# Layer norm means gathered inside the loops ahead, a value product moved into the attention loop, and other places for logits and weight casts

## What was changed

The statistics of a tile (`bn_stats`, `bn_aggr`) are taken on DVE in the recurrence, in the causal attention and in the single-head attention, each behind the loop's own add, into `k.stat` and `k.mean`. The three boundaries behind these take one root and one reciprocal for all tiles and only norm and split. The `wv` product, its add and its bias wait move from the boundary into the single-head attention's loop. The router's logits are made in the boundary instead of the routing block. The casts of the first expert weights (4 slots in the first mixture, 3 in place of 5 in the second) run in the boundary's late steps instead of ahead of the router's choice; the second mixture's other 14 casts are spread over 12 shared tiles. The first part of the weights is fetched by GpSimd's queue instead of SyncE's. In all boundaries the copy of turned tiles on ACT comes one step later, and boundaries without a product of their own have four PSUM buffers for turned tiles in place of two.

```diff
 def boundary(k, b):
-    PB, TB = 0, 2
+    PB, TB, AHEAD = (0, 2, 2) if b.produce else (0, 0, 4)
...
-        mean = k.sb(f"ln{e}_mean", [P, NT, 2], ctx=ctx)
+        mean = b.mean or k.sb(f"ln{e}_mean", [P, NT, 2], ctx=ctx)
...
+        if b.prefetch:
+            @block.gpsimd
+            def _(pool):
+                b.prefetch(pool)
...
             def turn(t):
                 pe.wait_ge(k.l_low.sem, k.l_low.at(t + 1))
-                pe.wait_ge(k.l_turned.sem, k.l_turned.at(t - 1))
-                out = ps[:, TB + t % 2, 0:D].bitcast(F16)
+                pe.wait_ge(k.l_turned.sem, k.l_turned.at(t - AHEAD + 1))
+                out = ps[:, TB + t % AHEAD, 0:D].bitcast(F16)
...
+            def root_all():
+                act.activation(sd[:, :], mean[:, :, 1], ACT.Sqrt, bias=k.eps[:, 0:1], scale=1 / NS ** 2).then_inc(k.l_std.sem, 1)
...
-                if s < H:
+                if s == 0 and b.mean:
+                    root_all()
+                elif s < H and not b.mean:
                     root(s)
...
-                if 0 < s <= H:
-                    turned(2 * s - 2)
-                    turned(2 * s - 1)
+                if 1 < s <= H + 1:
+                    turned(2 * s - 4)
+                    turned(2 * s - 3)
+                if b.slots and 5 <= s < 5 + b.slots.mix.early:
+                    b.slots.cast_high(act, s - 5)
...
             for s in range(H + 1):
+                if b.mean:
+                    if s == 0:
+                        invert_all()
+                    else:
+                        norm(2 * s - 2)
+                        norm(2 * s - 1)
+                else:
...
                 if s > 0:
                     low(2 * s - 2)
                     low(2 * s - 1)
                 for q in pieces_of(s):
                     split_low(q)
+                if b.slots and 6 <= s < 6 + b.slots.mix.early:
+                    b.slots.cast_low(dve, s - 6)
+            if b.slots:
+                for i in range(H - 5, b.slots.mix.early):
+                    b.slots.cast_low(dve, i)
...
 def recurrence(k):                                   # DVE, add(g)
                         last = dve.tensor_tensor(x, x, out(g, q), ALU.add)
                     last.then_inc(k.r_added.sem, 1)
+                    dve.wait_ge(k.r_added.sem, k.r_added.at(g + 1))
+                    for t in range(4 * g, 4 * g + 4):
+                        last = dve.bn_stats(k.stat[:, t, :], k.x[:, t, :])
+                    last.then_inc(k.l_stats.sem, 1)
+                    dve.wait_ge(k.l_stats.sem, k.l_stats.at(g + 1))
+                    for t in range(4 * g, 4 * g + 4):
+                        dve.bn_aggr(k.mean[:, t, :], k.stat[:, t, :])
...
-MIX1 = Mixture(1, E1, K1, 1, 2 * C * I1 + 2 * D, P, 5, (3, 5, 11, 17), 1.0)
+MIX1 = Mixture(1, E1, K1, 1, 2 * C * I1 + 2 * D, P, 3, (3, 5, 11, 17), 1.0)
...
+def logits(k, mix, wg):
+    def project(pe, g, part):
+        if part == 0:
+            for t in range(4 * g, 4 * g + 4):
+                products = [(w, x, c) for w, x in three(wg, (k.n_h, k.n_l)) for c in range(C)]
+                for n, (w, x, c) in enumerate(products):
+                    last = pe.matmul(k.ps[:, 7, t * mix.E:(t + 1) * mix.E], x[:, c, t * P:(t + 1) * P], w[:, c, :], start=(n == 0), stop=(n == len(products) - 1))
+            if g == G - 1:
+                last.then_inc(k.m_logits.sem, 1)
+    return project
...
 def route(k, mix, slots, scores, choose, r):
-            for t in range(NT):                      # PE: the 16 tiles' logits
...
-            last.then_inc(k.m_logits.sem, 1)
...
-            for i in range(mix.early):               # ACT
-                slots.cast_high(act, i)
             scores(act)
...
-            for i in range(mix.early):               # DVE
-                slots.cast_low(dve, i)
             choose(dve)
...
 def second_tiles(k, mix, slots, r, out):
-            return range(mix.early + u, mix.early + u + 1) if mix.early + u < mix.count else ()
+            rest, tiles = mix.count - mix.early, NT - 4
+            return range(mix.early + rest * u // tiles, mix.early + rest * (u + 1) // tiles) if u < tiles else ()
...
-            boundary(k, Boundary(weights, rows=True, fetch=fetch_ahead))
+            boundary(k, Boundary(weights, project=logits(k, mix, k.w["L0_ffn_Wg"]), rows=True, fetch=fetch_ahead, prefetch=lambda pool: slots.fetch(pool, (0,)), slots=slots, mean=k.mean))
...
-            produce = single_attention(k, stage, qp_t, ring, combine_with)
-            boundary(k, Boundary(weights, produce=produce, project=project, take=take, units=4))
+            single_attention(k, stage, qp_t, ring, combine_with)
+            boundary(k, Boundary(weights, project=project, take=take, units=4, mean=k.mean))
...
 def single_attention(k, stage, qp_t, ring, combine_with):      # PE
+                def values(n):
+                    pe.wait_ge(k.b_taken.sem, k.b_taken.at(n + 1))
+                    for c in range(C):
+                        last = pe.matmul(ps[:, FB, D:2 * D], o_t[n % 2][:, c, :], wv[:, c, :], start=(c == 0), stop=(c == C - 1))
+                    last.then_inc(k.b_valued.sem, 1)
...
                 for n in range(NQ + 2):
                     if n + 2 < NQ:
                         scores(n + 2)
+                    if n > 1:
+                        turn_outputs(n - 2)
                     if n < NQ:
                         turn(n)
                     if 0 < n <= NQ:
                         weigh(n - 1)
                     if n > 1:
-                        turn_outputs(n - 2)
+                        values(n - 2)
...
                     if n > 0:                        # DVE
                         outputs(n - 1)
+                    if n > 1:
+                        add(n - 2)
+                    if n > 2:
+                        stats(n - 3)
+                    if n > 3:
+                        vary(n - 4)
...
 def causal_attention(k, stage, q_t, k_t):            # DVE
                     if t > 0:
                         add(t - 1)
+                    if t > 1:
+                        stats(t - 2)
+                    if t > 2:
+                        vary(t - 3)
...
-            boundary(k, Boundary(weights, rows=True, fetch=lambda sp: slots.fetch(sp, (0,))))
+            boundary(k, Boundary(weights, project=logits(k, mix, k.w["L1_ffn_gate_w_t"]), rows=True, prefetch=lambda pool: slots.fetch(pool, (0,)), slots=slots, mean=k.mean))
```

More of the change, by code:

```diff
@@ L154, with __init__ @@
 class Boundary:
-    def __init__(self, weights, produce=None, project=None, take=None, fetch=None, prepare=None, rows=False, units=0, joined=None):
+    def __init__(self, weights, produce=None, project=None, take=None, fetch=None, prepare=None, rows=False, units=0, joined=None, slots=None, mean=None, prefetch=None):
         self.plain, self.split = weights
         self.produce, self.project, self.take = produce, project, take
-        self.fetch, self.prepare, self.rows, self.units = fetch, prepare, rows, units
+        self.fetch, self.prepare, self.rows, self.units, self.slots = fetch, prepare, rows, units, slots
         self.joined, self.columns = joined or ([], None)
+        self.mean, self.prefetch = mean, prefetch
 def boundary(k, b):
@@ L271, in turned @@
                 act.activation(k.n[:, :, :, t * P:(t + 1) * P].rearrange("p x c n -> p (x c) n"),
-                               ps[:, TB + t % 2, 0:D].bitcast(F16).rearrange("p (y n) -> p y n", n=P), ACT.Copy).then_inc(k.l_turned.sem, 1)
+                               ps[:, TB + t % AHEAD, 0:D].bitcast(F16).rearrange("p (y n) -> p y n", n=P), ACT.Copy).then_inc(k.l_turned.sem, 1)
             def split_high(q):
@@ L315, in vary, with invert_all @@
                 last.then_inc(k.l_varied.sem, 1)
+            def invert_all():
+                dve.wait_ge(k.l_std.sem, k.l_std.at(1))
+                dve.reciprocal(sd[:, :], sd[:, :]).then_inc(k.l_inv.sem, 1)
             def invert(s):
@@ L321, in norm @@
             def norm(t):
-                dve.wait_ge(k.l_inv.sem, k.l_inv.at(t // 2 + 1))
-                dve.wait_ge(k.l_varied.sem, k.l_varied.at(t // 2 + 1))
+                if b.mean:
+                    dve.wait_ge(k.l_inv.sem, k.l_inv.at(1))
+                else:
+                    dve.wait_ge(k.l_inv.sem, k.l_inv.at(t // 2 + 1))
+                    dve.wait_ge(k.l_varied.sem, k.l_varied.at(t // 2 + 1))
                 dve.tensor_scalar(xn[t % 4][:, :], k.x[:, t, :], mean[:, t, 0:1], sd[:, t:t + 1], ALU.subtract, ALU.mult).then_inc(k.l_normed.sem, 1)
@@ L334, in _ @@
             for s in range(H + 1):
[L335 to L348, removed]
+                if b.mean:
+                    if s == 0:
[3 more added lines that the diff above has]
+                        norm(2 * s - 1)
+                else:
+                    if s < H:
+                        add(s)
+                    if s > 0:
+                        invert(s - 1)
```

(75 more changed lines are left out.)

8 lines of the change are left out of this document (3 added, 5 removed).

## The computation

```python
x = x + L0_xattn(layernorm(x), ctx, mask, ...)      # 16 heads, 257 context rows per sequence
x = x + L0_attn(layernorm(x), W1, b1, W2, b2, ...)  # gated linear recurrence over the 32 tokens
x = x + L0_ffn(layernorm(x), ...)                   # logits = n @ Wg, top 2 of 8 experts + shared expert
x = x + L1_xattn(layernorm(x), ctx, ...)            # one head: softmax(q k^T) (ctx @ wv + bv)
x = x + L1_attn(layernorm(x), ...)                  # causal attention, one head
x = x + L1_ffn(layernorm(x), ...)                   # sigmoid gate, top 4 of 16 experts + shared expert

def layernorm(x): return (x - mean(x)) / sqrt(var(x) + 1e-5)
```

## Where the time went without the edit

| what | value |
|---|---|
| median of three runs | 1430.0 us |
| the profiled execution, its own time | 1439.44 us |
| its span in the profile | 1437.2 us |
| busy: PE, DVE, ACT, POOL | 1150.0, 1026.9, 828.1, 439.2 us |
| boundary ahead of the first mixture | about 519 to 545 us |
| its routing block | about 545 to 576 us, DMA 400 to 413 GB/s |
| single-head attention | about 945 to 1027 us, most of it with DMA at 346 to 351 GB/s |
| boundary behind it | 1027.9 to 1073.8 us |
| causal attention | 1074 to 1104 us |
| boundary ahead of the second mixture | about 1104 to 1129 us |
| its routing block | about 1130 to 1196 us |

### Its profile

The page is one execution under the profiler, slowest core; times in us unless marked ns, Lnnn a source line. Parts: engine busy times, 40 slices in busy tenths (PEclk is TensorE's granted clock), DMA queues, the critical chain, the costliest instruction groups (busy, mean ns, idle before and its releaser), DMA issues. The chain is left out here.

```text
span 1437.2 us, 41178 instructions
## 1 busy us (share of the span) xinstructions
PE 1150.0 (80%) x13430; PEld 853.3 (59%) x13430; DVE 1026.9 (71%) x2885; ACT 828.1 (58%) x2163; POOL 439.2 (31%) x480
## 2 busy tenths in 40 slices
PE   4899999999688753999999995576797237899960
PEld 2688888888434442998888883342456214677740
DVE  6699999999636777797666563742547798777757
ACT  6678887887469944685444441441364536666640
POOL 0555555554030000001333331030012005777770
PEclk9999999999889875999999998597898558999995
DMA  3333333332100038401111111999402612333338
GB/s 101 97 77 80 79 83 77 79 80 54 64 0 1 1 104 329 167 2 53 50 49 50 50 46 60 336 289 349 156 1 71 252 50 68 103 104 104 104 104 292
DMA packets 111934, 151.45 MB, mean 105 GB/s; under 512 B 13632, under 2 KB 96960, under 8 KB 111680
## 3 DMA queue, kind: packets, MB, share of 16 engines
q1 hardware_dynamic: 95792, 114.11, 25.3%
q0 software_dynamic: 11328, 30.95, 7.0%
q10 hardware_dynamic: 4688, 4.72, 1.0%
HBM read 127.97 MB, written 21.76 MB: 104 GB/s over the span
## 5 line engine op out<-in xcount | busy, mean ns | idle before, releaser
L1291 ACT ACTIVATE mixture_and_attentions_h<-ps,mixture_and_attentions_b 128x128 f32<-128x128 f32 x440 | 125.2, 373 | 135.5 <-PE ps L1243 134.3
L1243 PE MATMUL ps<-xture_and_attentions_m_w 128*128 128x128 f16 x1872 | 155.7, 219 | 1.7 <-DVE xture_and_attentions_m_w L1319 1.7
L1243 PEld LDWEIGHTS ps<-xture_and_attentions_m_w 128*128 x1872 | 129.1, 98 | 36.3 <-issue 2.7
L648 POOL TENSOR_TENSOR ads_and_recurrence_ctx_s<-ads_and_recurrence_ctx_c,ads_and_recurrence_ctx_s 128x512 f16<-128x512 f32 x64 | 74.2, 1160 | 177.8 <-ACT ads_and_recurrence_ctx_s L577 177.8
L1599 POOL DMA_INDIRECT tage_second_mixture_rows<-n_rows,e_second_mixture_r_token x79 | 80.5, 1019 | 133.3 <-POOLq L1002 109.5
L597 ACT ACTIVATE ads_and_recurrence_probs<-ps,s_and_recurrence_neg_max 128x257 f32<-128x257 f32 x256 | 117.7, 480 | 1.1 <-DVE s_and_recurrence_neg_max L679 1.1
L1261 PE MATMUL ps<-xture_and_attentions_m_w,ixture_and_attentions_hs 128*128 x312 | 117.4, 379 | 1.0 <-DVE xture_and_attentions_m_w L1344 1.0
L1371 POOL DMA_INDIRECT ture_and_attentions_rows<-n_rows,e_and_attentions_r_token x39 | 38.7, 992 | 256.9 <-POOLq L1002 159.6
L1327 DVE TENSOR_SCALAR ixture_and_attentions_hs<-mixture_and_attentions_h 128x512 f16<-128x512 f32 x110 | 47.7, 434 | 87.0 <-PE ps L1262 73.0
L1475 PE MATMUL ps<-stage_second_mixture_m_w,stage_second_mixture_x_s 128*128 x474 | 91.0, 329 | 2.8 <-DVE stage_second_mixture_m_w L965 2.8
L688 DVE TENSOR_SCALAR _heads_and_recurrence_pn<-ads_and_recurrence_probs,heads_and_recurrence_inv 128x256 f32<-128x256 f32 x256 | 79.8, 371 | 8.3
(11 more groups left out here) (401 smaller groups left out, 3272.5 us busy)
## 6 DMA issues: line engine op xcount, KB each, us to landing
ads_and_recurrence_ctx_t<-in_ctx_t SPq DMA_DIRECT2D x64, 257.0 KB, 2.7
e_and_attentions_b_ctx_t<-in_ctx_t SPq DMA_DIRECT2D x15, 1028.0 KB, 9.2
ure_and_attentions_b_ctx<-in_ctx SPq DMA_DIRECT2D x30, 512.0 KB, 8.3
xture_and_attentions_m_w<-in_m_w SPq DMA_DIRECT2D x2, 5632.0 KB, 37.3
ds_and_recurrence_mask_i<-in_mask SPq DMA_DIRECT2D x256, 32.1 KB, 1.7
tage_second_mixture_rows<-y_rows SPq DMA_DIRECT2D x16, 512.0 KB, 9.7
stage_second_mixture_m_w<-in_m_w SPq DMA_DIRECT2D x2, 3840.0 KB, 20.5
xture_and_attentions_m_w<-in_m_w SPq DMA_DIRECT2D x1, 5120.0 KB, 16.5
```

What stands on the lines that cost most here:

```text
L1243: last = pe.matmul(ps[:, UB + 2 * (u % 2) + f // PER, (f % PER) * P:(f % PER + 1) * P], slots.of(e, c, at, P), a[:, c, :], start=(n == 0), ...
L1291: last = act.activation(h32[n][:, at:at + P], ps[:, UB + 2 * (u % 2) + n, at:at + P], ACT.Silu, scale=1 / (WS * NS), bias=b1[:, bass.ds(e ...
```

## Timing with the edit

Change in run time: +0.31%.

| | median | range | runs |
|---|---|---|---|
| kernel before | 1434.49 us | 1427.45 to 1437.14 | 37 |
| changed kernel | 1438.58 us | 1432.52 to 1442.97 | 37 |

The ratio is 1.0031, with a 95% interval of 1.0022 to 1.0040: the change costs 4.1 us. The 1430.0 us shown ahead of the prediction was the median of the first three runs.

A forecast was written before the change was run, and what follows sets the result against it. The prediction took serial chains between blocks, not one engine, as the bound where the change acts. Minus 2.5 (first mixture), minus 5 (single-head attention), minus 5.5 (second mixture) and plus 2 (later copy) gave minus 11: 1419 us, range 1408 to 1427.

The forecast's parts named there:

- the later copy: Copy of turned tiles one step later: delays the end of the other three boundaries by about 0.7 us each, plus 2.
- the boundary behind the single-head attention: Loses eight products of 1.89 us; ACT then paces about as PE does; minus 9 to 10 us.
- The value product in the attention's loop: Single-head attention: hides behind DMA, but some five iterations and the last tile's chain follow the last transfer; plus 4 to 5 us.
- The first mixture: Recurrence, boundary and routing ahead of the first choice together: net minus 2.5 us.
- The recurrence: Pays 2.3 us of statistics per group on DVE, the last two groups on its tail: plus 4 us.
- The way to the choice: First mixture: with casts gone from the routing block, the choice starts about 6 to 7 us earlier.
- the early steps: First mixture's boundary: 1.9 us each without statistics; with casts in four late steps, the boundary shortens by only about 1 us.
- The second mixture: Causal loop, way to the choice and shared tiles together: net minus 5.5 us.
- the way to the gate: Second mixture: the choice, which started behind five casts, should start about 11 us earlier.
- the causal loop: DVE has 0.62 us idle per tile and gets about 0.55 more work; with waits and tail plus 2.5 us.
- The two further casts in the shared tiles: Second mixture: two casts move into the shared tiles, where DVE is full; plus 3 us.
- The strongest way to the other side: Statistics pace causal and attention loops, 22 us; only 16 us of earlier casts gained; about 1438 us; no separate chance given.

## Looking back

### Why the prediction was wrong

The main cause of the outcome is the order on ACT: with the copy of the turned tiles one step later in every boundary, the changed kernel took 1438.6 us; with that copy put back in the four boundaries that do not feed a mixture, and nothing else changed, it took 1426.1 us. These 12.5 us turn a loss of 0.3% against the kernel before (1434.5 us) into a gain of 0.6%.

**What the later copy does.** The prediction gave it 2 us: "The later copy of turned tiles delays the end of the other three boundaries by about 0.7 us each". This is the step that failed. It treated the copy as an item at the end, but it stands in a circle. PE projects a group of four tiles once all four are copied; ACT takes the finished projection of the group before, and with the new order copies the last two tiles only behind that take. So PE stands idle at a group while ACT takes and copies: 3.9 us of waits in the first boundary, which grew from 30.7 to 33.9 us, and 4.8 us in the boundary behind the single-head attention, for which the prediction had no such term. With the copy in its own step these boundaries took 30.1 and 36.7 us, and the one ahead of the single-head attention 32.8 in place of 36.1 us. The boundary ahead of the recurrence paid nothing: 35.8 us with the later copy, 36.4 and 36.1 us without it, although PE waited 9.1 us for the copy and 1.5 us for DVE there, in place of 11.9 us for DVE.

**What hid part of it.** The three boundaries that were to grow by 2 us grew by 2.4 us in all (3.3, -1.0 and 0.1 us). That this comes near the forecast is luck. The one ahead of the single-head attention is 3 us shorter than in the kernel before once the copy is back in its step, with the same waits of PE: 24.6 us of busy PE became 21.4 us, at a mean granted clock of 0.76 in place of 0.69. A second profile of each order has 0.70 before and 0.76 with the copy in its step. The prediction had no term for this, and why the clock rises sooner stays open; in neither trace did PE wait for a PSUM buffer of turned tiles. Where the later copy stayed, profiles of the same code took from 35.2 to 38.1 us there, so the share of this boundary in the loss is the least certain.

**Ahead of the mixtures the later copy is a gain.** Put back there too, it makes the two ways to the choice 7.8 us longer, and the kernel 8.7 us (1434.8 us): ACT then waits 0.86 us per step for PE's turning. There the logits are small and no take stands ahead of the copy. So of the later copy in all six boundaries 3.8 us of loss are left, and of the time that the prediction took off the ways to the choices for the statistics and casts (6.5 and 11 us) only 0.6 and 3.9 us come without the later copy, which it did not count as a gain.

**The boundary behind the single-head attention.** The prediction took 9 to 10 us off it, with ACT pacing "about as PE does". Measured: 4.8 us, from 46.3 to 41.5. With the copy in its own step it takes 36.7 to 37.2 us, which is the forecast, though PE has only the 1.2 GHz level (granted clock 0.50) for 12 us of it. The size came out, and the copy, forecast to touch only the other boundaries, ate half of it.

**The value product in the attention's loop.** Hidden by the transfers, then 4 to 5 us behind the last one, said the prediction. Measured: from the attention's start to its last scores it took 70.1 us before and 69.1 us after, so there the product was hidden, and the tail behind them grew from 9.0 to 18.0 us. The number of iterations was about right, the price of each was too small: an iteration went from about 1.6 us to 3.36 us. 0.67 us of that is PE waiting for DVE's add because product and turned outputs share a PSUM bank; with the product in another bank the iteration took 2.50 us and the whole kernel 3.0 us less, 1435.6 us. The other 0.9 us of the longer iteration are about what the product takes on PE (1.13 us). The tail paid 9.0 us where the sum had 4 to 5, and 3.5 us of that are the shared bank, whose wait the diff shows: without it the tail took 14.6 us.

**The first mixture.** The recurrence paid 3.1 us (forecast 4). The way to the choice got 4.2 us shorter and not 6 to 7: the prediction put the early steps at 1.9 us and had no term for the rows, each of which has to be stored before its buffer is used again. The steps without a cast were faster than that, 1.6 us, but ACT waits 5.7 us for stored rows, where it waited 1.7 us. The row buffer came free 10.0 us into the boundary, when a 2 MB transfer of weights had landed, and 9.5 us into it before; a faster step arrives sooner at the same transfer. Fetching the weights with SyncE in place of GpSimd changed neither wait (5.1 us) nor time (1439.1 us).

**The second mixture.** Right in sign and near in size: the way to the gate 8.1 us shorter (forecast 11, here too row stores take 5.1 us where they took 1.3), the causal loop 1.7 us longer (forecast 2.5, with DVE's idle time down from 0.62 to 0.25 us per tile). The two further casts in the shared tiles were to cost 3 us and cost nothing that the stage shows (242.7 us against 243.2).

**The strongest way to the other side.** The statistics were to pace both loops for 22 us, which would have made about 1438 us. They did not: the causal loop grew by 1.7 us, and what the attention's loop paid was the value product. That the measured 1438.6 us is this rival's number is chance; the kernel came out slower by another road.

**The base.** The sum was taken off 1430.0 us, the median of three runs; 37 runs have 1434.5 us. That is 4.5 us of the distance between 1419 and 1438.6 us. The other 15 us are the difference between a forecast gain of 11 us and a measured loss of 4.1 us. The copy (12.5 us) and the bank (3.0 us) were measured one at a time and not together, and they do not divide these 15 us: part of the 12.5 us is the shorter boundary that nobody forecast. By stages the changed kernel is 2.7 us shorter, 8 us short of the forecast; the largest misses are the boundary behind the single-head attention (4.7 us), that attention (3.5 us), the way to the second choice (2.9 us), the first boundary (2.6 us) and the way to the first choice (2.3 us), with 3.5 us to the good behind the second choice. That the medians say 4.1 us longer goes with the granted clock of the profiled executions: both of the kernel before (1439.4 and 1437.7 us) had 0.889 and 0.888, where 12 executions with 0.889 or less have a median of 1436.3 us; that of the changed kernel had 0.897, where 11 with that or more have 1435.8 us. This is a correlation; what makes the clock differ from one execution to the next is not shown.

### What to carry to other kernels

When an instruction is moved one step later on an in-order engine, follow what that engine now does ahead of it: if the instruction in front waits for the engine that needs the moved one, the move closes a circle and can cost at every round, not once at the end. One helper that serves several stages can gain in some and lose in others by the same edit (here 7.8 us gained in two stages and 11.9 us lost in three), so forecast it stage by stage. Work that is moved under a stream of transfers is free only until the last transfer: count the iterations behind it, and price each with its new waits, those of a shared PSUM bank included.

### What the runs showed that was not expected

The end of the attention leaves PE idle for 5.0 us in the changed kernel (1035.1 to 1040.2 us), and the granted clock is at the 1.2 GHz level from 1039 to 1051 us, in a boundary that starts at 1036.9 us; before, the value products kept PE at work there. Windows of the changed kernel (busy us per engine, PEclk as a share of full speed, DMA share, GB/s):

```profile
1039.00:1051.00 12.00, 6.43 (x32) 3.50 (x33) 8.25 (x24) 7.15 (x19) 0.00 (x0) 0.50 0.19 59
```

and of the kernel before, over 15 us from the same point of its boundary, 2.1 us behind its start:

```profile
1030.00:1045.00 15.00, 11.16 (x63) 7.56 (x62) 14.67 (x48) 8.51 (x23) 0.00 (x0) 0.97 0.15 46
```

Even so, this boundary took only 37 us once the copy was back in its step, with the granted clock at 0.50 for 12 us of it too (1033 to 1045 us, it starts at 1030.5 us).
